# Gathering the experts' rows back by place, in eight transfers issued during the last experts

### Which function is being tuned?

```python
buf = jnp.zeros((E, C, x.shape[1]), x.dtype).at[sorted_eid, pos].set(x[tok], mode='drop')
gu = jnp.einsum('ech,ehf->ecf', buf, w13)
g, u = jnp.split(gu, 2, axis=-1)
act = jax.nn.silu(g) * u
eo = jnp.einsum('eci,eih->ech', act, w2)
out_slots = eo[sorted_eid, pos]
routed = jnp.zeros_like(x).at[tok].add(out_slots * flat_w[order][:, None])
```

### Which lines change?

A place is gathered instead of a tile: one transfer brings place i of four tiles (`h` is 0 for tiles 0 to 3, 1 for 4 to 7), 512 KB in pieces of 1 KB. As the places are ordered by expert and the experts run downwards, place i is complete once expert i has scattered; so places 3, 2 and 1 are issued after experts 3, 2 and 1, and place 0 after expert 0. The eight pieces have buffers of their own. TensorE sums the pieces in the order they come; the sixteen matmuls are gone, and the sums of tiles 4 to 7 end ahead of the attention. The PSUM banks of sums, transposes and queries are laid out anew.

```diff
+        def back_of(h, i):
+            piece = 4 * D
+            rows = x_rows[:, :, :].rearrange("p b d -> p (b d)")
+            place = {(0, 3): rows[:, 0:piece], (0, 2): rows[:, piece:2 * piece],
+                     (0, 1): turned_buf[:, 0:piece], (1, 3): turned_buf[:, piece:2 * piece],
+                     (0, 0): at_back[:, 0:piece], (1, 2): at_back[:, piece:2 * piece],
+                     (1, 1): at_back[:, 2 * piece:3 * piece], (1, 0): at_back[:, 3 * piece:4 * piece]}
+            return place[h, i].rearrange("p (t d) -> p t d", d=D)
...
         def sum_bank(p):
-            return (4, 6, 2, 5)[p]
+            return (6, 7, 4, 5)[p]
         def x_bank(p):
-            return (5, 7, 7, 5)[p]
+            return (0, 0, 7, 5)[p]
         def q_bank(p):
-            return (4, 6, 4, 6)[p]
+            return (1, 6, 4, 6)[p]
...
-            def back(t):
-                if t >= 4:
-                    sp.wait_ge(sem("back_read"), t - 3)
-                sp.dma_start(e_back[:, t % 4, :, :].rearrange("p i d -> p (i d)"),
-                             slots.rearrange("(p k) d -> p (k d)", p=P)[:, t * TOP1 * D:(t + 1) * TOP1 * D])\
-                    .then_inc(sem("back", t % 4), 16)
+            def back(h, i):
+                sp.dma_start(back_of(h, i), slots.rearrange("(p t i) d -> p t i d", p=P, t=B)[:, 4 * h:4 * h + 4, i, :])\
+                    .then_inc(sem("piece_in" if h else "back", i), 16)
+            def served(k):
+                for i in range(3):
+                    sp.wait_ge(sem("served", i), 16 * CT * len(range(i, k + 1, 3)))
...
-                for k in range(E1 - 2, E1):
-                    last_row(k)
-                for i in range(3):
-                    sp.wait_ge(sem("last", i), 16 * len(range(i, E1, 3)))
-                    sp.wait_ge(sem("served", i), 16 * CT * len(range(i, E1, 3)))
-                for t in range(B):
-                    back(t)
+                for i in range(TOP1 - 1, -1, -1):
+                    served(expert_at(i))
+                    back(0, i)
+                    back(1, i)
+                    if i >= 2:
+                        last_row(E1 + 1 - i)
...
+            def sum_back(h, i):
+                pe.wait_ge(sem("piece_in" if h else "back", i), 32 if h else 16)
+                for t in range(4 * h, 4 * h + 4):
+                    last = nc.tensor.matmul(ps[:, sum_bank(t // 2), (t % 2) * D:(t % 2 + 1) * D], diag(t, i), back_of(h, i)[:, t % 4, :],
+                                            start=(i == TOP1 - 1 and t % 2 == 0), stop=(i == 0), skip_group_check=True)
+                    if i == 0 and t % 2:
+                        last.then_inc(sem("back_sum"), 1)
+            def sums_first():
+                pe.wait_ge(sem("back_diag"), 2)
+                pe.wait_ge(sem("wT_half"), 4)
+                sum_back(0, 3)
+                pe.wait_ge(sem("e_y"), E1)
+                sum_back(1, 3)
+                sum_back(0, 2)
+                sum_back(0, 1)
+                for i in range(3):
+                    pe.wait_ge(sem("last", i), 16 * len(range(i, E1, 3)))
+                seatless(range(4))
+                sum_back(0, 0)
+                sum_back(1, 2)
+                sum_back(1, 1)
...
-            no_seat()
-            keep_busy(16, 3)
-            sum_back(0)
-            sum_back(1)
+            sums_first()
             turn_x(0)
+            seatless(range(4, 8))
             queries(0)
             turn_x(1)
+            sum_back(1, 0)
             queries(1)
-            sum_back(2)
             turn_q2(0)
             for n in range(8 * B + 2):
                 b = n // 8
-                if n == 1:
-                    sum_back(3)
```

More of the change, by code:

```diff
@@ L215, in build @@
         f_h16 = ar.take([2, 2, T], F16)
+        routing_at = ar.at
         f_lg = ar.take([B, E1])
@@ L249, in build @@
         wq_i = ar.take([2, KD, D], BF16)
-        ar.at = at_back = ARENA - 4 * TOP1 * D
-        e_back = ar.take([4, TOP1, D])
+        at_back = arena[:, routing_at:routing_at + 4 * TOP1 * D]
         over_T = k_st[0:E1, :, :, :, :].rearrange("p k h i d -> p (k h i d)").bitcast(F32)
@@ L268, in build @@
         a2_rc = ar.take([H2])
-        assert ar.at <= at_back
         ar = Arena()
@@ L456, in _ @@
             for k in range(LORA_T):
-                sp.dma_start(fold[k], a["w2"][k]).then_inc(sem("fold_in", k), 16)
+                sp.dma_start(fold[k], a["w2"][k]).then_inc(sem("piece_in", k), 16)
             sp.dma_start(wr[:, :, :], a["wr"]).then_inc(sem("late_in"), 16)
@@ L1607, in fold_products @@
                     pe.wait_ge(sem("lora_in"), 16 * LORA_E)
-                pe.wait_ge(sem("fold_in", k), 16)
+                pe.wait_ge(sem("piece_in", k), 16)
                 rows = slice(e * LORA_R, (e + 1) * LORA_R)
@@ L1725, in keep_busy @@
                                      start=True, stop=True, skip_group_check=True)
[L1727 to L1734, removed]
             def seatless(tiles):
@@ L1739, in seatless @@
                     nc.tensor.matmul(ps[:, sum_bank(t // 2), (t % 2) * D:(t % 2 + 1) * D], over_T[:, t * S:(t + 1) * S], last_rows,
[L1740 to L1752, removed]
+                                     start=False, stop=False, skip_group_check=True)
+            def sum_back(h, i):
[19 more added lines that the diff above has]
+                sum_back(1, 1)
             def turn_x(p):
-                if p == 2:
-                    pe.wait_ge(sem("turned"), 2 * KD * 4 + 2)
+                if p:
+                    pe.wait_ge(sem("turned"), 2 * KD * 4 + p)
                 for t in (2 * p, 2 * p + 1):
@@ L1769, in queries @@
                     pe.wait_ge(sem("projections_in"), 16 * 4)
[L1770 to L1773, removed]
+                if p in (1, 2):
+                    pe.wait_ge(sem("back_added"), 2 * p - 1)
+                elif p == 3:
+                    pe.wait_ge(sem("q2_step"), 4 + 2)
                 for t in (2 * p, 2 * p + 1):
@@ L1812, in weigh_v2 @@
                     pe.wait_ge(sem("oT"), n // 4)
-                elif i == 0:
-                    pe.wait_ge(sem("back_added"), 3)
                 for j in range(4):
@@ L2567, in add_back @@
             def add_back(p):
-                dve.wait_ge(sem("back_read"), 2 * p + 2)
+                dve.wait_ge(sem("back_sum"), p + 1)
                 both = x[:, 2 * p:2 * p + 2, :].rearrange("p t d -> p (t d)")
```

### What does the profiler show before the change?

The page is one execution under the profiler, slowest core; times in us unless marked ns, Lnnn a source line. Parts: engine busy times, 40 slices in busy tenths (PEclk is TensorE's granted clock), DMA queues, the critical chain, the costliest instruction groups (busy, mean ns, idle before and its releaser), DMA issues.

```text
span 998.4 us, 17163 instructions
## 1 busy us (share of the span) xinstructions
PE 855.2 (86%) x6369; PEld 530.3 (53%) x6369; DVE 677.4 (68%) x1405; ACT 520.3 (52%) x840; POOL 326.1 (33%) x258
## 2 busy tenths in 40 slices
PE   5978999957457877888888999889899899999997
PEld 3434656544335666565544555555455556565654
DVE  7995889779956777175345489668776657744444
ACT  4713345454336787155668743563556785433332
POOL 2631334321674555303035671102354335100000
PEclk9987999988768999797989999999999999999999
DMA  8974344210247786422023453111455345433332
GB/s 273 330 261 123 106 121 128 76 61 2 96 154 248 217 247 204 140 81 65 2 62 98 131 186 96 48 49 33 137 180 164 123 128 164 153 96 106 101 97 88
DMA packets 60207, 129.12 MB, mean 129 GB/s; under 512 B 9283, under 2 KB 25041, under 8 KB 60130
## 3 DMA queue, kind: packets, MB, share of 16 engines
q1 hardware_dynamic: 55522, 119.17, 38.6%
q0 software_dynamic: 4608, 8.94, 2.4%
HBM read 83.95 MB, written 48.27 MB: 132 GB/s over the span
## 4 chain that ended last, share of the span: by engine, by line
PE 45%; DVE 18%; issue 15%; ACT 10%; POOL 7%; DMA 5%; SPq 1%; POOLq 0%; ACTq 0%; DVEq 0%
PE ps L1462 18%; PE ps L1478 8%; DMA arena<-seats 4%; POOL seats L745 3%; PE ps L1830 2%; DVE x L2319 2%; PE ps L1549 1%; PE ps L1816 1%; PE ps L1750 1%; POOL arena L704 1%; PE ps L1405 1%; ACT arena L1306 1%; DVE ctx_sb L2303 1%; POOL W L764 1%; PE ps L1366 1%
## 5 line engine op out<-in xcount | busy, mean ns | idle before, releaser
L1462 PE MATMUL ps<-turned_buf,W 128*128 128x512 f16 x576 | 135.3, 385 | 2.3 <-POOL W L767 1.4
L1462 PE MATMUL ps<-turned_buf,wb 128*128 128x512 f16 x576 | 134.0, 382 | 2.5 <-DVE ctx_sb L2303 2.0
L2303 DVE SCALAR_TENSOR_TENSOR ctx_sb<-ps,ctx_sb 128x512 f32<-128x512 f32 x96 | 66.2, 689 | 100.1 <-PE ps L1462 72.5
L2310 DVE TENSOR_TENSOR ctxT<-ctx_sb,ctxT 128x512 f16<-128x512 f32 x96 | 70.4, 733 | 65.0 <-ACT ctxT L1026 64.5
L764 POOL TENSOR_SCALAR W<-W 128x768 f32<-128x768 f32 x32 | 69.3, 2165 | 130.1 <-ACT wb L1038 68.3
L1026 ACT ACTIVATE ctxT<-ctx_sb 128x512 f16<-128x512 f32 x96 | 60.2, 627 | 93.7 <-DVE ctx_sb L2303 93.6
L1018 ACT ACTIVATE ctx_sb<-ps 128x512 f32<-128x512 f32 x96 | 57.2, 596 | 91.1 <-PE ps L1462 90.9
L1462 PEld LDWEIGHTS ps<-turned_buf,W 128*128 128x128 f16 x576 | 56.0, 100 | 65.2 <-issue 6.8
L1462 PEld LDWEIGHTS ps<-turned_buf,wb 128*128 128x128 f16 x576 | 55.7, 99 | 63.6 <-DVE ctx_sb L2303 3.5
L1405 PE MATMUL ps<-turned_buf,W 128*128 128x512 f16 x360 | 86.6, 394 | 2.5 <-issue 2.5
L752 POOL DMA_INDIRECT slots<-arena x64 | 62.9, 983 | 50.2 <-ACT arena L1089 37.2
(11 more groups left out here) (413 smaller groups left out, 1705.7 us busy)
## 6 DMA issues: line engine op xcount, KB each, us to landing
W<-in_w SPq DMA_DIRECT2D x77, 384.0 KB, 3.7
seats<-k_st SPq DMA_DIRECT2D x8, 1152.0 KB, 10.9
arena<-seats SPq DMA_DIRECT2D x32, 288.0 KB
kept<-W SPq DMA_DIRECT2D x24, 384.0 KB, 4.1
kept<-wb SPq DMA_DIRECT2D x24, 384.0 KB, 4.3
W<-kept SPq DMA_DIRECT2D x24, 384.0 KB, 3.0
wb<-kept SPq DMA_DIRECT2D x24, 384.0 KB
wb<-in_w SPq DMA_DIRECT2D x18, 384.0 KB, 10.5
```

What stands on the lines that cost most here:

```text
L1462: last = nc.tensor.matmul(bank(4 + n), w4[k % 4][:, w, n * D + c * P:n * D + (c + 1) * P], x16[:, i, c, half * HALF:(half + 1) * HALF], st ...
L2303: nc.vector.scalar_tensor_tensor(h_g[:, g % 2, :], bank(5), 1.0 / WSCALE, h_s[:, g % 2, :], ALU.mult, ALU.mult).then_inc(sem("gated"), 1)
L2310: nc.vector.tensor_tensor(h_16[:, g % 2, 1, :], h_g[:, g % 2, :], h_16[:, g % 2, 0, :], ALU.subtract)\
```

### What were the times without the change?

| what | value |
|---|---|
| median time of three runs | 1001.01 us (1001.0 to 1003.0) |
| span of the profiled execution | 998.4 us |
| TensorE busy | 855.2 us (86%) |
| VectorE busy | 677.4 us (68%) |
| ScalarE busy | 520.3 us (52%) |
| GpSimd busy | 326.1 us (33%) |

### Faster or slower?

About level: a run takes 0.41% more time than it did.

The kernel after took 1005.17 us in the median of 11 runs (1002.16 to 1011.73), the kernel before in runs beside it 1002.01 us (1000.66 to 1006.41, 11 runs). The ratio is 1.0041 with a 95% interval of 1.0023 to 1.0060: slower by some 4 us.

The account below looks back on a forecast made before the run. The prediction took a serial tail after the last expert's scatter, with TensorE as the other limit, to bound the kernel; 4 us plus 1 us, together 5 us off 1001.0, led to a forecast of 996.4 us, range 993.3 to 1001.0.

Parts of the forecast that it names:

- The 5 us of gain: Whole change: 4 us from finishing the first pair of tiles earlier and 1 us at the attention's start, together 5 us.
- the first pair 4 us sooner: Sums after the experts: the first two tiles are ready at 416 to 417.5 us instead of 421.2, 4 us.
- That early issue is worth 4 to 5 us: Experts' end: three of four places are gathered under it, only place 0 after 410.83 us; 4 us, 5 with attention's start.
- The way to the other side: Without the sixteen matmuls TensorE stays at half clock through sums, queries, first scores: 7 us more, about 1003 us; slower 0.12.
- The gain in the attention's start: Attention's start: the sum of the last two tiles leaves it, but VectorE is nearly full there; counted as 1 us.

### Why was the prediction wrong?

I forecast 996.4 us (993.3 to 1001.0), faster with chance 0.70; the kernel took 1005.17 us, slower by a ratio of 1.0041 (1.0023 to 1.0060). The 5 us of gain taken off the 1001.0 us of before give 996.0; the 0.4 us more stand in none of its terms.

**The main cause.** The first pair of tiles is complete with place 0, the last of a token's four rows to come. Gathered by place, in pieces of one place of four tiles, it is the seventh of eight transfers, and twenty matmuls stand ahead of it on TensorE, sixteen of sums and four for rows without a seat; gathered by tile, the first pair needed the first two transfers. At full clock this costs as much as the early issue gives; in some executions TensorE, having waited for a late piece, also does the rest at half clock. From the end of ScalarE's copy of the last expert's rows to the first addition to x the kernel before took 16.6 and 15.0 us in two profiled executions. The kernel after took 16.6 us in one, with a granted clock of 1.00 on the last sums, and 21.2 and 21.4 us in two, with 0.50. These executions took 1000.8, 1011.2 and 1009.7 us. How many of the timed runs had the half clock is not known, and that it makes the whole loss of the timed runs is not shown.

**The step that failed: the first pair 4 us sooner.** I had three of four places gathered under the experts' end, so that only place 0 was to come after it, and twenty matmuls done in 8.8 us at half clock; the first pair was to be finished 11.3 to 12.8 us after the copy. Both terms were too small.

The pieces came too late. I gave scatters and gathers that share the DMA engines a microsecond. With 1 MB of gathers in flight, a scatter that had been followed by its gather after 1.5 us was followed after 4.5 us. So place 2 was issued at 409.62 instead of near 406.6, just ahead of the end of the last scatter's issue at 410.22, and place 1 at 411.21. Place 1's sums could start only 11.6 to 12.7 us after the copy, when the first pair was to be finished; the four sums of place 1, the four rows without a seat and place 0's two sums for the first pair still stood there, and took 5.0 us at full clock and 8.7 to 8.8 us mostly at half. With one gather of 512 KB in flight instead of two, the gap of 4.5 us was 2.6 us. The Trainium skill, DMA: Bandwidth & Descriptors, section Queues, rings and completion order, says that each engine goes round robin between the queues it has work for; the delay fits engines that are shared, and no run here tells that rule from another.

The price of a sum was wrong by two. I read a row of 32 matmuls of 0.22 us as 32 sums. It is sixteen: a product of 32-bit data stands as two rows, and a sum costs 0.44 us at full clock (7.07 us over sixteen, in the kernel before) and 0.90 us at half (3.58 us from 424.63 to 428.21 over four, in the kernel after). The twenty that I priced at 8.8 us at half clock are 18 us there, which from the first piece at 407.3 gives 425.3 us, later than the 421.2 of before. At full clock 8.8 us happens to be right, and there it was mainly the late pieces that took the gain: with the first two of TensorE's waits filled, at full clock throughout, the first addition still came only 16.3 us after the copy. The Trainium skill, Perfetto Trace Analysis, section Engine Utilization, halves the array's output rate for FP32_LOW_HIGH. The time here shows more than a factor of two: a matmul on 16-bit data with 512 columns took 0.22 us (48 in 10.52 us at full clock), a sum on 32-bit data with half the columns 0.44 us, four times as much per column. No run shows which form of 32-bit product the sums are.

**That early issue is worth 4 to 5 us: right in size, and given back.** With the clock held and the gathers by place all issued after the last scatter the first addition was 21.9 us after the copy, and the time 1011.85 us (ratio 1.0089, 1.0055 to 1.0122); with early issue and TensorE's waits filled by matmuls whose result nobody reads, it was at 16.3 to 17.4 us. But by tile and late, the order of before, it is 15.0 to 16.6 us. With the transfers and sums of the first four tiles put ahead of the others, and the clock held, it came to 14.1 us, with place 1's sums starting 9.2 us after the copy, and the kernel to 1001.53 us (ratio 0.9988, 0.9963 to 1.0014), against 1.0041 for the change as it was made. That the order and the clock together take the loss away is thus shown in timed runs; the share of each is not.

**The way to the other side: named, with the wrong chance.** I priced TensorE staying at half clock without its sixteen idle matmuls at 1003 us, and gave slower a chance of 0.12. The sixteen removed matmuls as such are not shown to cost time: with them alone taken out of the kernel before, the first addition came at 16.9 us instead of 16.6 and 15.0, and the time changed by a ratio of 1.0013, though its interval (0.9985 to 1.0041) leaves room for a loss. It is the new order, in which every piece waits for its own transfer, that had TensorE idle for 2.5 to 2.9 us ahead of sums which then ran at half clock; with that one wait filled, the first addition was back at 17.2 us. The Trainium skill, TensorE: Matmul & The Clock Gate, section HAM oscillation, describes a kernel whose matmuls are too short for the waits between them and start at the lower clock each time; two of the three executions agree in part, as their sums began at full clock and fell to half in their course (in one, 1.00 from 416 to 418 us, 0.67 to 420, 0.50 then), and the third, with a wait of 1.5 us, kept the full clock.

**The gain in the attention's start: not there.** I counted 1 us, as the last sums leave that stretch. The second exponential does follow the first after 1.7 us (445.06 and 446.79) instead of 4.9 us (436.52 and 441.42). But the sums went ahead of the first, which comes 16.5 us after the first addition to x in the execution of after at full clock (436.54 and 420.02) instead of 15.3 (436.52 and 421.25), and by the fourth nothing is left: 445.87 - 420.02 = 25.85 us after that addition, and 447.00 - 421.25 = 25.75 us in the kernel before.

**What stays open.** With TensorE's waits filled the first addition was back at 16.3 to 17.4 us, yet the times were 1004.9, 1008.2 and 1006.2 us, ratios 1.0026 (0.9998 to 1.0054), 1.0047 (1.0026 to 1.0069) and 1.0018 (0.9985 to 1.0051), so filling the waits alone is not shown to give the time back. In their profiles a later part of the attention ran longer at half clock: from its thirteenth to its twenty-fifth exponential 50.9 to 53.1 us, against 47.6 and 48.9 us in the two executions of before. The order with the first four tiles ahead took 53.1 us there, which outweighs its earlier first addition. But the kernel before without its sixteen matmuls took 53.8 us too, and the execution of after at 1009.7 us 49.6. Whether the change has a part in that or only an execution's chance was not settled; nor was the half-first order tried without filling the waits.

### What carries over to other kernels?

Starting a gather early pays only as far as the first consumer needs little of it: ask how many transfers, and how much work in matmuls of measured length, stand in order before the first result, and send the pieces of that result first. A gather that overlaps the scatters which gate the next gather slows them, so count the landing of the scatter with the gather in flight. And before trusting a row's count, divide it by the calls in the source.

### What did the runs show of the hardware that was not expected?

- The same program's sums ran at a granted clock of 1.00 in one execution and 0.50 in two (16.6 against 21.2 and 21.4 us to the first addition), after idle times of 1.51 us and of 2.46 and 2.90 us; the clock fell after the work was taken up again, not in the wait.
- A GpSimd scatter was followed by the gather waiting for it after 1.5 us with the DMA engines nearly empty, 2.6 us with one gather of 512 KB in flight and 4.5 us with two.
- Holding the clock in one stretch did not hold it in the next: with the first two waits filled, the attention from 475 to 495 us ran at 0.50 throughout, against 0.85 and 1.00 in its two halves in the kernel before. This is one execution of each.
- A matmul on 32-bit data with 256 columns took 0.44 us at full clock, one on 16-bit data with 512 columns 0.22 us.
